# Low half of a block's Gelu values: one DVE instruction of 2048 columns in place of two of 1024

## The diff under test

DVE makes the low half of all four j of a block in one instruction, once all four Gelu results are there. `down` waits once, before its first j, for that one instruction. `lo_done` counts one for a block, not two. The values computed are the same.

```diff
@@ down (TensorE) @@
                 for j in range(HC):
-                    if j % (HC // 2) == 0:
-                        pe.wait_ge(lo_done, n * 2 + (1 + j // (HC // 2)))
+                    if j == 0:
+                        pe.wait_ge(lo_done, n + 1)
                     cols = slice(j * P, (j + 1) * P)
@@ split_block (VectorE) @@
             def split_block(n):
                 g = n % 2
-                for j in range(0, HC, 2):
-                    dve.wait_ge(gelu_done, n * HC + (j + 2))
-                    dve.tensor_tensor(gl[:, g, j:j + 2, :], g32[:, g, j:j + 2, :], top_halves(g32[:, g, j:j + 2, :]), ALU.subtract)\
-                        .then_inc(lo_done, 1)
+                dve.wait_ge(gelu_done, (n + 1) * HC)
+                dve.tensor_tensor(gl[:, g, :, :], g32[:, g, :, :], top_halves(g32[:, g, :, :]), ALU.subtract).then_inc(lo_done, 1)
```

## The program it belongs to

```python
x = x + 0.5 * _L0_ffn_ref(_layernorm(x), ...)
x = x + _L0_attn_ref(_layernorm(x), ...)
x = x + 0.5 * _L0_ffn_ref(_layernorm(x), ...)

def _L0_ffn_ref(x, ...):
    logits = xf @ gate_w + gate_b
    top_w, top_i = jax.lax.top_k(logits, K)              # K = 2 of E = 8
    gw = jax.nn.softmax(top_w, axis=-1).astype(xf.dtype)
    ...
    for e in range(E):
        h = jax.nn.gelu(xf @ w1[e] + b1[e], approximate=False)     # 128 -> 512
        out = out + combine[:, e:e + 1] * (h @ w2[e] + b2[e])      # 512 -> 128
    shared = jax.nn.gelu(xf @ ws1 + bs1, approximate=False) @ ws2 + bs2
    return (out + shared).reshape(orig_shape)
```

## The kernel as it stood

| | before |
|---|---|
| median of 3 runs | 989.21 us (987.22 to 991.84) |
| profiled execution: its time | 986.34 us |
| profiled execution: span of the trace | 984.6 us |
| mean granted TensorE clock | 0.939 of full speed |
| TensorE matmul (PE) busy | 825.5 us, 84% |
| VectorE (DVE) busy | 658.7 us, 67% |
| GpSimd (POOL) busy | 573.4 us, 58% |
| ScalarE (ACT) busy | 548.1 us, 56% |
| chain that ended last, by engine | PE 30%, DVE 20%, POOL 18%, issue 11%, ACT 7% |

### Its profile

One profiled execution on the slowest core, in us unless ns is written; L12 is line 12 of the kernel. 1 busy time (PEld: TensorE's weight loads), 2 busy tenths in 40 slices (PEclk: granted clock), 3 DMA queues, 4 the chain that ended last, 5 costly groups with the idle time before them and its releaser, 6 DMA issues.

```text
span 984.6 us, 28771 instructions
## 1 busy us (share of the span) xinstructions
PE 825.5 (84%) x9547; PEld 729.9 (74%) x9578; DVE 658.7 (67%) x1902; ACT 548.1 (56%) x1256; POOL 573.4 (58%) x543
## 2 busy tenths in 40 slices
PE   2483888898699999989999999488699988997894
PEld 2252777778598988989677789478598987897673
DVE  5794666676858767596797796486666635545565
ACT  3553556646466766676645566266466654664541
POOL 3673554578772476716578107527251577777775
PEclk9986889999899999999999999789799998998997
DMA  6855443555434555434443325144254553777732
GB/s 197 234 144 126 113 107 97 131 140 130 113 101 127 135 121 127 125 84 128 109 95 81 94 59 125 44 113 114 59 115 139 124 138 111 152 178 167 157 100 75
DMA packets 232791, 118.87 MB, mean 121 GB/s; under 512 B 141583, under 2 KB 223310, under 8 KB 232654
## 3 DMA queue, kind: packets, MB, share of 16 engines
q1 hardware_dynamic: 216270, 83.44, 34.1%
q0 software_dynamic: 16384, 33.59, 13.0%
HBM read 25.99 MB, written 59.51 MB: 87 GB/s over the span
## 4 chain that ended last, share of the span: by engine, by line
PE 30%; DVE 20%; POOL 18%; issue 11%; ACT 7%; DMA 3%; SPq 2%; ACTq 1%; POOLq 0%; DVEq 0%
POOL yg L537 13%; POOL slots_in L523 6%; DVE gl L1103 5%; PE yps L672 4%; PE yps L674 4%; PE yps L673 4%; ACT g L790 4%; PE hps L649 3%; DVE X L1043 3%; PE hps L650 3%; PE hps L648 3%; DVE st L884 2%; ACT xn L754 2%; PE c L616 2%; PE c L584 2%
## 5 line engine op out<-in xcount | busy, mean ns | idle before, releaser
L523 POOL DMA_INDIRECT slots_in<-xhl,idx x256 | 281.4, 1099 | 316.4 <-DVE idx L964 207.5
L790 ACT ACTIVATE g<-hps,b1t 128x256 f32<-128x256 f32 (+1 forms) x832 | 349.8, 518 | 119.5 <-PE hps L650 114.0
L672 PE MATMUL yps<-w2h,g 128*128 (+1 forms) x1920 | 346.0, 225 | 51.4 <-DVE gl L1103 51.4
L1103 DVE TENSOR_TENSOR gl<-g 128x1024 bf16<-128x1024 f32 x240 | 288.6, 1223 | 144.8 <-ACT g L790 141.8
L674 PE MATMUL yps<-w2h,gl 128*128 (+1 forms) x1920 | 345.2, 225 | 0.0
L673 PE MATMUL yps<-w2l,g 128*128 (+1 forms) x1920 | 345.2, 225 | 0.0
L537 POOL DMA_INDIRECT yg<-slots_out,gix x256 | 283.3, 1107 | 85.7 <-issue 77.4
L648 PE MATMUL hps<-xT,w1h 128*128 128x256 bf16 (+1 forms) x801 | 234.4, 293 | 17.5 <-issue 15.8
L649 PE MATMUL hps<-xT,w1h 128*128 128x256 bf16 (+1 forms) x832 | 245.8, 295 | 2.1 <-issue 0.5
L650 PE MATMUL hps<-xT,w1l 128*128 128x256 bf16 (+1 forms) x832 | 245.7, 295 | 0.0
L672 PEld LDWEIGHTS yps<-w2h,g 128*128 128x128 bf16 x1920 | 194.2, 101 | 58.2 <-issue 47.0
(11 more groups left out here) (140 smaller groups left out, 661.0 us busy)
## 6 DMA issues: line engine op xcount, KB each, us to landing
slots_out<-yout SPq DMA_DIRECT2D x88, 256.0 KB
slots_in<-xhl SPq DMA_DIRECT2D x16, 512.0 KB, 3.6
slots_in<-zero SPq DMA_DIRECT2D x54, 128.0 KB, 5.9
X<-in_L_attn_x_dram SPq DMA_DIRECT2D x8, 512.0 KB, 5.9
wst<-in_L_ffn_w_dram SPq DMA_DIRECT2D x16, 256.0 KB, 5.0
slots_in<-xhl,idx POOLq DMA_INDIRECT x256
yg<-slots_out,gix POOLq DMA_INDIRECT x256
out_dram<-X SPq DMA_DIRECT2D x32, 128.0 KB
```

Source lines behind the costliest of these rows:

```text
L523: pool.indirect_dma_start(xbuf[:, :], bass.IndirectOffsetOnAxis(idx[:, f % 2, a:a + 1], 0), xhl[:, f % 2, a % TILES, :], None).then_inc(sc ...
L672: pe.matmul(bank[:, t, :], gh, at_expert(w2h, e, cols), start=False, stop=False)
L790: last = act.activation(g32[:, n % 2, j, own], hps[j][:, own], ACT.Gelu, bias=b1t[:, bass.ds(e * HC + j, 1)])
L1103: dve.tensor_tensor(gl[:, g, j:j + 2, :], g32[:, g, j:j + 2, :], top_halves(g32[:, g, j:j + 2, :]), ALU.subtract)\
```

## A guess before measuring

The prediction saw no single limit: TensorE works through up and down, and the chain passes between TensorE, DVE and GpSimd. 8 plus 3 less 2 is 9 us slower, so 998 us, range 986 to 1009 us.

## On the chip

The edit cost 5.7% of the run time.

The changed kernel takes 1045.22 us (median of 4 runs, 1042.58 to 1050.26), 1.0572 of the kernel before (95% interval 1.0519 to 1.0624): 5.7% slower, about 56 us.

A forecast was written before the change was run, and what follows sets the result against it.

The forecast's parts named there:

- the saved instruction start: On DVE, where both low halves run back to back: one start saved, at most 0.1 us for each of 120 blocks.
- the later release: DVE waits for all Gelu results, so the merged low half ends about 1.1 us later, delaying TensorE and DVE's next work.
- 8 plus 3 less 2 us: Sum over the kernel: 8 us TensorE waits, 3 us later normalising, less 2 us saved starts, giving 9 us slower.
- 8 us from TensorE's later release: TensorE's 11 waits for the low half, each 1.1 us longer: 12 us, two thirds of it reaching the end.
- 3 us through DVE's later work: DVE's statistics come later, delaying ScalarE's normalising and TensorE's transposes (16 waits, 47.1 us): about 3 us more.
- the 2 us of the prediction: Gain on the path from saved DVE instruction starts over 120 blocks: perhaps 2 us.
- The rival: GpSimd's gathers absorb the 11 TensorE waits, Gelu waits are idle, only saved starts show: about 985 us; within 0.5% had 0.28.

## Looking back

### Why the prediction was wrong

**The direction was right, the size was not.** The prediction said 998 us with 986 to 1009; the kernel took 1045.22 us. It weighed the saved instruction start and the later release, and nothing else.

**The main cause was left out.** The step that failed is the sum itself, 8 plus 3 less 2 us: it has no term for what a longer DVE instruction does to GpSimd's indirect DMAs. About half of the loss, 1.0572 / 1.0274 = 1.029 or some 29 us of 56, comes from the length of the DVE instruction and not from when it is released. With the change's late waits kept and two instructions of 1024 columns put back, the kernel took 1013.69 us and not 1045.22. A GpSimd indirect DMA issued while the low half runs is held until that instruction ends, and ends about 0.83 us after it. Fewer DMAs are held after the change, but each for much longer: of the 512, 117 that started inside a low half took over 1.05 us before (0.55 us beyond 0.95 us in the mean), and 93 after (1.51 us in the mean). Over all 512, the time beyond 0.95 us each is 564.7 - 512 x 0.95 = 78 us before and 639.8 - 486.4 = 153 us after, twice as much for twice the length. Those DMAs feed the path: routed blocks need the scatter, combining needs the gather, and DVE's combining stood 105.6 us waiting for gathered rows and not 77.2.

**What shows it.** With the changed kernel's one instruction of 2048 columns replaced by one as long and as late that reads a single SBUF input, the DMAs took 982 (scatter) and 958 ns (gather), where the change had 1244 and 1255, and the kernel took 982.76 us, 62 us less. (It writes the rounded value and not the low half, which changes what is computed but not the number of blocks or DMAs.) With four instructions of 512 columns and the change's late waits the kernel took 999.91 us, and with the waits of before 977.39 us, 1% faster than before. So length moves the time at either release.

Removing the hold altogether gave back twice the 29 us, for the instructions of 1024 columns hold too: before already paid for it, and the trace showed it. Its indirect DMAs had a mean of 1.10 us where those alone took 0.95, and this pair, POOL's row and then DVE's, stood in its timeline:

```profile
624.36 2.76 POOL L537 DMA_INDIRECT yg<-slots_out,gix  x1 [0.30 <-issue]
627.42 0.94 POOL L537 DMA_INDIRECT yg<-slots_out,gix  x1 [0.30 <-issue]
```

```profile
623.94 2.35 DVE L1103 TENSOR_TENSOR gl<-g 128x1024 bf16<-128x1024 f32 x2
```

Here two back to back held a DMA as one long instruction would: 626.29 + 0.83 = 627.12 us. That happened to 10 of the 37 that started inside the first of such a pair; 26 got through while the second ran. One merged instruction leaves no such gap. The prediction had GpSimd, with 18% of the chain on it, only as a place that might absorb delay, and never asked why neighbours on one line differ threefold.

The Trainium skill's page "SBUF — State Buffer", section "Who interferes with whom", says that a DVE instruction with two SBUF inputs contends with a GpSimd instruction that reads SBUF. The traces agree: the subtraction reads two SBUF inputs and held the indirect DMAs, whose indices lie in SBUF, and the form with one input did not. The same section infers that `tensor_tensor` leaves descriptor generation alone; these DMAs were held all the same, 2.23 us in place of 0.96, and the measurement decides. Which of their steps waits, the reading of the indices or another, no run separates.

**The late release was seen, with its smaller half taken for the larger.** The prediction had 8 us from TensorE's later release and 3 us through DVE's later work, 11 us. With both delays and instructions of 1024 columns the loss measured 2.7%, about 27 us. With TensorE alone waiting once for both instructions the kernel took 992.57 us, 0.69% or about 7 us more than before: that term was right. With DVE alone waiting for all four Gelu results it took 1003.76 us, 1.93% or about 19 us more: that term was too small by a factor of six. It was priced at the waits for normalised values only. Every product of DVE came later, and TensorE's waits for normalised values, expert choices and counts grew from 61.1 to 75.1 us, 8.3 us of this in the waits for normalised values alone.

**The length of the merged instruction was right.** Estimated 2.25 to 2.3 us, measured 2.291. DVE's work on low halves fell by 14.0 us, from 288.6 to 274.6, which is 0.12 us a block where the prediction had at most 0.1. No run measures what that saving is worth alone, the 2 us of the prediction. The run with four instructions of 512 columns had 17 us more DVE work and was faster: the shorter hold was worth more than that work cost.

**The rival pointed the wrong way.** It had GpSimd's gathers absorb the waits, and 985 us. GpSimd's gathers and scatters were where about half of the loss arose.

**What stays open.** The one-input form is also another operation (a maximum for a subtraction). So the runs show that this form does not hold; that the second input is the reason is supported by it and by the page, but not isolated. How much of the 56 us runs through the granted clock was not separated: it fell from 0.939 to 0.918 while TensorE waited more, and TensorE was busy 842.4 us where it had been 825.5 for the same matmuls.

### What to carry to other kernels

When one engine's instruction is made longer, look at what every other engine does inside it: compare a line's mean with its undisturbed duration (here 1.10 against 0.95 us), and lay the long ones beside the other engine's rows. A DVE instruction of two SBUF inputs beside indirect DMAs from GpSimd may be cheaper cut up, starts and all: four of 512 columns beat two of 1024 by 1.0% at the early release, and most of the DMAs that started inside a piece got through before the next one ended. And a wait of an in-order engine delays its whole list behind it, so price it by everything that the engine makes next and not by the one consumer whose wait was moved.

### What the runs showed of the hardware

- An indirect DMA issued on GpSimd during a DVE subtraction of two SBUF inputs ended 0.82 to 0.85 us after that instruction, in the rows shown, whether it was 1.22 or 2.29 us long, and so did 93 of 94 in the whole trace with 2.29 us (0.82 to 0.86). Beside a DVE instruction reading one SBUF input, 2.28 us long, 156 of them took 0.958 us in the mean.
- Of 37 indirect DMAs that started inside the first of two such subtractions back to back (1024 columns each), 26 ended 0.78 to 1.0 us after the first and 10 some 0.83 us after the second.
- Mean time of an indirect DMA (L523, L537) by length of the low half: 1244 and 1255 ns at 2048 columns, 1095 and 1084 at 1024, 1047 and 1013 at 512, all at the late release, and 982 and 958 ns with one input.
- DVE's subtraction took 691 ns for 512 columns, 1223 for 1024 and 2291 for 2048. The Trainium skill's page "VectorE: DVE Perf Modes", section on the TRN2 errata, gives (N+151)/0.96 ns, which is 691, 1224 and 2291: the traces agree.
